# Row statistics of a layer norm moved from VectorE to ScalarE for three of four chunks

## What was changed

For the first three chunks the row statistics no longer come from VectorE's two batch-norm instructions. ScalarE makes them in two passes over the same PSUM tile: `row_means` sums each row of four 128x128 parts with its accumulator and scales the sums to the negative mean, `row_squares` sums the squares of the rows less the mean. `rstd_of`, `scale_of`, `normed` and the shift stand at later slots. The last chunk keeps its former statistics. In the diff the declarations of the three small tiles and three semaphores are left out.

```diff
...
@@ -1045,10 +1051,34 @@
                     n, slot = b % BLOCKS * NE4, b * NE4 % S_RING
                     A(carry[:, n:n + NE4], s_sb[:, slot:slot + NE4, T - 1], ACT.Copy).then_inc(s_carry_done, 1)
 
+            def row_means(g):
+
+                act.wait_ge(s_out_ps, g + 1)
+                for j in range(TT):
+                    A(junk[:, j, :], m_ps[:, 0, j * P:(j + 1) * P], ACT.Identity, accum_out=msum[:, j:j + 1]).then_inc(s_msum_ready, 1)
+                act.wait_ge(s_msum_ready, TT * (g + 1))
+                if g > 0:
+                    act.wait_ge(s_shift_ready, g)
+                A(nmean[:], msum[:], ACT.Copy, scale=-1.0 / D_MODEL).then_inc(s_nmean_ready, 1)
+
+            def row_squares(g):
+
+                act.wait_ge(s_nmean_ready, g + 1)
+                for j in range(TT):
+                    A(junk[:, j, :], m_ps[:, 0, j * P:(j + 1) * P], ACT.Square, bias=nmean[:, j:j + 1], accum_out=vsum[:, j:j + 1]).then_inc(s_vsum_ready, 1)
+
+            def spread_of(g):
+
+                if g == NCH - 1:
+                    act.wait_ge(s_mv_done, TT)
+                    return mv[:, :, 1], 1.0
+                act.wait_ge(s_vsum_ready, TT * (g + 1))
+                return vsum[:], 1.0 / D_MODEL
+
             def rstd_of(g):
 
-                act.wait_ge(s_mv_done, TT * (g + 1))
-                A(lnv[:], mv[:, :, 1], ACT.Ln, scale=1.0 + EPS, bias=epsq_ap).then_inc(s_lnv_ready, 1)
+                var, unit = spread_of(g)
+                A(lnv[:], var, ACT.Ln, scale=(1.0 + EPS) * unit, bias=epsq_ap).then_inc(s_lnv_ready, 1)
                 act.wait_ge(s_lnv_ready, g + 1)
                 A(rstd[:], lnv[:], ACT.Exp, scale=-0.5).then_inc(s_rstd_ready, 1)
 
@@ -1068,10 +1098,10 @@
 
             def scale_of(g):
 
-                act.wait_ge(s_mv_done, TT * (g + 1))
+                var, unit = spread_of(g)
                 if g > 0:
                     act.wait_ge(s_q_ready, g)
-                A(lnw[:], mv[:, :, 1], ACT.Ln, bias=eps_ap).then_inc(s_lnw_ready, 1)
+                A(lnw[:], var, ACT.Ln, scale=unit, bias=eps_ap).then_inc(s_lnw_ready, 1)
                 act.wait_ge(s_lnw_ready, g + 1)
                 if g > 0:
                     act.wait_ge(s_t1_ready, g)
@@ -1098,10 +1128,10 @@
                 (3, 1, lambda g: res_copy(g, 0)), (4, 1, lambda g: res_copy(g, 1)), (9, 0, lambda g: y_start(H * g) if g > 0 else None),
                 (12, 1, silu), (15, 1, xdbl_copy), (15, 1, lambda g: bc_part(g, 0)), (17, 1, lambda g: softplus_in(g, 0)),
                 (17, 1, lambda g: bc_part(g, 1)), (18, 1, lambda g: softplus_log(g, 0)), (19, 1, lambda g: bc_part(g, 2)),
-                (19, -1, x_twice), (21, 1, lambda g: softplus_in(g, 1)), (22, 1, lambda g: softplus_log(g, 1)), (25, -1, mT_copy), (25, -1, rstd_of), (25, -1, scale_of),
-                (25, 0, lambda g: y_start(H * g + 1)), (27, -1, normed), (28, 2, rms_scale), (30, -1, alpha_exp), (31, -1, ratio_exp), (31, 2, hT_copy)]
+                (19, -1, x_twice), (21, 1, lambda g: softplus_in(g, 1)), (22, 1, lambda g: softplus_log(g, 1)), (24, -1, row_means), (25, -1, mT_copy), (25, -1, row_squares), (27, -1, rstd_of), (27, -1, scale_of),
+                (25, 0, lambda g: y_start(H * g + 1)), (28, -1, normed), (28, 2, rms_scale), (30, -1, alpha_exp), (31, -1, ratio_exp), (31, 2, hT_copy)]
             pieces_last = [
-                (2, -1, x_twice), (9, 0, lambda g: y_start(H * g)), (11, -1, rstd_of), (11, -1, mT_copy), (11, -1, scale_of), (13, -1, normed),
+                (2, -1, x_twice), (9, 0, lambda g: y_start(H * g)), (11, -1, row_means), (11, -1, mT_copy), (12, -1, row_squares), (13, -1, rstd_of), (13, -1, scale_of), (15, -1, normed),
                 (15, -1, alpha_exp), (16, -1, ratio_exp), (20, 0, x_twice), (25, 0, lambda g: y_start(H * g + 1))]
             act.dma_start(small_sb[:], small).then_inc(s_small_in, 16)
             ln_exp()
@@ -1272,7 +1302,7 @@
                 for j in range(TT):
                     V.bn_stats(st[:, j, :], m_ps[:, 0, j * P:(j + 1) * P]).then_inc(s_st_done, 1)
                 for j in range(TT):
-                    dve.wait_ge(s_st_done, TT * g + j + 1)
+                    dve.wait_ge(s_st_done, j + 1)
                     V.bn_aggr(mv[:, j, :], st[:, j, :]).then_inc(s_mv_done, 1)
 
             def shift(g):
@@ -1280,7 +1310,10 @@
                 dve.wait_ge(s_rstd_ready, g + 1)
                 if g > 0:
                     dve.wait_ge(s_x1_ready, g)
-                V.scalar_tensor_tensor(out=nmr[:], in0=mv[:, :, 0], scalar=-1.0, in1=rstd[:], op0=ALU.mult, op1=ALU.mult).then_inc(s_shift_ready, 1)
+                if g == NCH - 1:
+                    V.scalar_tensor_tensor(out=nmr[:], in0=mv[:, :, 0], scalar=-1.0, in1=rstd[:], op0=ALU.mult, op1=ALU.mult).then_inc(s_shift_ready, 1)
+                else:
+                    V.tensor_tensor(nmr[:], nmean[:], rstd[:], ALU.mult).then_inc(s_shift_ready, 1)
 
             def best_of(g):
 
@@ -1396,8 +1429,8 @@
                                 w_u[:, h * P:(h + 1) * P].unsqueeze(1).to_broadcast([P, D_CONV, P]), ALU.mult).then_inc(s_w_uk_ready, 1)
 
             pieces = [
-                (21, -1, stats), (23, -1, shift), (26, -1, route_tokens), (30, -1, rank_tokens), (31, -1, make_alpha)]
-            pieces_last = [(9, -1, stats), (11, -1, shift), (13, -1, route_tokens), (17, -1, make_alpha), (17, -1, rank_tokens)]
+                (25, -1, shift), (26, -1, route_tokens), (30, -1, rank_tokens), (31, -1, make_alpha)]
+            pieces_last = [(13, -1, shift), (13, -1, route_tokens), (17, -1, make_alpha), (17, -1, rank_tokens)]
 
             dve.wait_ge(s_small_in, 16)
             dve.wait_ge(s_aneg_ready, 1)
```

More of the change, by code:

```diff
@@ L182, in fused_mamba_routed_ffn @@
         mv = sb("mv", [P, TT, 2])
+        msum = sb("msum", [P, TT])
+        nmean = sb("nmean", [P, TT])
+        vsum = sb("vsum", [P, TT])
         lnv = sb("lnv", [P, TT])
@@ L321, in fused_mamba_routed_ffn @@
         s_mv_done = sem("mv_done")
+        s_msum_ready = sem("msum_ready")
+        s_nmean_ready = sem("nmean_ready")
+        s_vsum_ready = sem("vsum_ready")
         s_lnv_ready = sem("lnv_ready")
```

## The computation

```python
def _layernorm(x, axis=-1, eps=1e-05):
    m = jnp.mean(x, axis=axis, keepdims=True)
    v = jnp.var(x, axis=axis, keepdims=True)
    return (x - m) / jnp.sqrt(v + eps)
...
h = x * jax.lax.rsqrt(jnp.mean(x * x, axis=-1, keepdims=True) + eps) * norm_w
u, res = jnp.split(h @ in_w, 2, axis=-1)
u = silu(causal_conv(u))
dt, Bm, Cm = jnp.split(u @ x_proj_w, [64, 80], axis=-1)
delta = softplus(dt @ dt_w + dt_b)
s_t = exp(delta * A) * s_t-1 + (delta * u) * Bm          # a scan over the tokens
y = ((s_t * Cm).sum(n) + u * D) * silu(res)
mamba = y @ out_w + x
x = _layernorm(x + mamba)                                # the norm that is changed
eid = argmax(x @ centroids.T); alpha = sigmoid(sum(x * centroids[eid]))
xn = (x - mu) * rsqrt(var + EPS)                         # mu, var: rows of x again
out = x + alpha * (relu((xn * ln_g[eid] + ln_b[eid]) @ w1[eid] + b1[eid]) @ w2[eid] + b2[eid])
out = _layernorm(x + ffn(x))
```

## The kernel as it stood

| what | value |
|---|---|
| median of 3 runs | 337.81 us (337.21 to 339.08) |
| profiled execution: time, span | 337.5 us, 335.5 us |
| VectorE (DVE) busy | 268.4 us, 80% |
| GpSimd (POOL) busy | 236.1 us, 70% |
| TensorE (PE) busy | 229.0 us, 68% |
| ScalarE (ACT) busy | 215.1 us, 64% |
| scan stage 52 to 256 us: DVE, POOL, ACT, PE busy | 202.76, 193.79, 140.13, 131.34 us of 204 |

### Profiler output for the unedited kernel

One profiled execution on the slowest core, in us unless ns is written; L12 is line 12 of the kernel. 1 busy time (PEld: TensorE's weight loads), 2 busy tenths in 40 slices (PEclk: granted clock), 3 DMA queues, 4 the chain that ended last, 5 costly groups with the idle time before them and its releaser, 6 DMA issues. The chain is left out here.

```text
span 335.5 us, 4446 instructions
## 1 busy us (share of the span) xinstructions
PE 229.0 (68%) x1069; PEld 115.5 (34%) x1069; DVE 268.4 (80%) x426; ACT 215.1 (64%) x491; POOL 236.1 (70%) x157
## 2 busy tenths in 40 slices
PE   3894476783695769469577644783254989899990
PEld 2331121110221126122114310531021478799990
DVE  1312769999999999999999999999999473466661
ACT  5649346988755996964899754446252266587761
POOL 0400248999999997998999998989897241544443
PEclk9997579755589758759895955585558768999996
DMA  5406994039349229317503924920067906899800
GB/s 176 135 7 184 201 222 145 10 54 217 105 123 214 49 36 221 121 63 203 145 8 67 233 76 141 215 54 0 16 184 243 321 27 182 262 347 338 271 20 8
DMA packets 26314, 47.34 MB, mean 141 GB/s; under 512 B 3608, under 2 KB 8966, under 8 KB 26289
## 3 DMA queue, kind: packets, MB, share of 16 engines
q1 hardware_dynamic: 24672, 44.64, 48.6%
q0 software_dynamic: 1472, 2.41, 2.2%
q10 hardware_dynamic: 144, 0.02, 0.0%
HBM read 24.67 MB, written 6.06 MB: 92 GB/s over the span
## 5 line engine op out<-in xcount | busy, mean ns | idle before, releaser
L1589 POOL TENSOR_TENSOR cs<-s_sb,c_rep 128x1024 f32<-128x1024 f32 x63 | 147.6, 2356 | 39.6 <-DVE s_sb L1247 37.2
L1039 ACT ACTIVATE dA_ps<-delta_x,a_neg 128x512 f32<-128x512 f32 x128 | 85.7, 683 | 52.1 <-DVE s_sb L1247 46.6
L1247 DVE TENSOR_TENSOR_SCAN s_sb<-dA_ps,carry,dbu 128x512 f32<-128x512 f32 x64 | 77.3, 1263 | 0.2
L1247 DVE TENSOR_TENSOR_SCAN s_sb<-dA_ps,dbu 128x512 f32<-128x512 f32 x64 | 74.0, 1204 | 0.9 <-ACT dA_ps L1039 0.3
L1223 DVE TENSOR_TENSOR dbu<-du_x,b_ps 128x1536 f32<-128x1536 f32 (+1 forms) x31 | 56.7, 1830 | 2.3 <-PE b_ps L749 2.3
L773 PE MATMUL y_ps<-cs,const_sb 128*32 128x512 f32 x256 | 48.9, 827 | 4.6 <-POOL cs L1589 3.4
L749 PE MATMUL b_ps<-bc_parts,selb 96*128 96x512 bf16 x32 | 15.9, 497 | 48.6 <-DVE dbu L1223 47.2
L1648 POOL DMA_INDIRECT out<-late,conv x23 | 22.6, 984 | 31.0 <-DVE late L1480 27.9
L623 PE MATMUL m_ps<-conv,w_uk 128*128 128x512 f32 x64 | 34.2, 666 | 4.8 <-ACT conv L948 4.8
L1577 POOL TENSOR_TENSOR dbu<-du_x,b_rep 128x512 f32<-128x512 f32 x25 | 31.9, 1275 | 0.4 <-DMA du_x<-early 0.4
L749 PEld LDWEIGHTS b_ps<-bc_parts,selb 96*128 96x128 bf16 x32 | 3.4, 106 | 77.4 <-DVE dbu L1223 58.4
(11 more groups left out here) (198 smaller groups left out, 377.4 us busy)
## 6 DMA issues: line engine op xcount, KB each, us to landing
early<-in_w_pack SPq DMA_DIRECT2D x23, 515.0 KB, 5.0
delta_x<-early SPq DMA_DIRECT2D x32, 256.0 KB, 4.8
du_x<-early SPq DMA_DIRECT2D x32, 256.0 KB, 5.2
b_rep<-bc_dram SPq DMA_DIRECT2D x16, 256.0 KB, 3.3
c_rep<-bc_dram SPq DMA_DIRECT2D x16, 256.0 KB, 3.4
xs_dram<-zrow SPq DMA_DIRECT2D x8, 393.0 KB, 5.5
conv<-xs_dram SPq DMA_DIRECT2D x23, 65.5 KB, 4.3
x_sb<-in_x SPq DMA_DIRECT2D x4, 256.0 KB, 3.5
```

The source lines that it names most:

```text
L1039: A(dA_ps[:, G % DA_RING, :], delta_x[:, h, e, :], ACT.Exp, scale=a_neg[:, n:n + 1]).then_inc(s_dA_ready, 1)
L1247: V.tensor_tensor_scan(s_sb[:, G % S_RING, :], dA_ps[:, G % DA_RING, :], dbu[:, b % 2, e, :], init, ALU.mult, ALU.add).then_inc(s_scan_don ...
L1589: G_.tensor_tensor(cs[:, o:o + 2, :], s_sb[:, i:i + 2, :], c_rep[:, q, :].unsqueeze(1).to_broadcast([P, 2, T]), ALU.mult).then_inc(s_cs_po ...
```

## Measured

Run time went up by 0.6%.

The changed kernel takes 340.02 us (median of 20 runs, 336.23 to 342.12) against 337.07 us (20 runs, 335.61 to 340.31): 1.006 times the time before, 95% interval 1.0031 to 1.0089. It is slower by about 2 us by that ratio. The ratio is that of the means of the fast runs, 339.57 and 337.55 us (two of the 20 runs after, 341.70 and 342.12 us, fell in a slower state), and so it is smaller than the quotient of the medians.

The account below looks back on a forecast made before the run. The prediction took VectorE to set the pace inside the scans, busy for 202.76 of 204 us. Gains of 0 + 0.7 + 0.9 = 1.6 us over the three chunks gave 336.3 us, range 334.6 to 338.7 us.

Parts of the forecast that it names:

- Three blocks of statistics: In the scans, VectorE loses three blocks of 1.12 us, 3.4 us at most, all on the path that sets the end.
- VectorE's shift waits for the inverse deviation: First chunk: inverse deviation at about 137 us, VectorE waits, next scan starts near 137.1 instead of 138.01 us.
- Both passes of ScalarE: Per chunk, some 1.8 us a pass, 3.9 us with the mean's scaling; first hidden in a hole, second not.
- the squares of the RMS norm: First chunk: some 3 us on ScalarE make slot 29's decay late, so the remaining 0.9 us goes too.
- The second and third chunk: They lack the first chunk's RMS norm squares on ScalarE and should keep about 0.7 and 0.9 us.
- The other side: First two chunks: ScalarE's 3.9 us fall behind the mT copy, VectorE loses about 1 us each, 339.8 us; slower by over 0.5%: 0.16.

## Looking back

### Why the prediction was wrong

The main cause of the slower time: behind the removed statistics VectorE came to the shift (`nmr`, negative mean times inverse deviation, a 128x4 product of two SBUF tiles) while GpSimd was inside its own products, and the shift was held until a GpSimd operation ended, 1.16, 0.37 and 4.36 us instead of 0.14, 0.51 and 0.61. That cost 4.98 us net, a wait of 0.33 us for the inverse deviation included, more than the 3.32 us that the statistics gave. The same shift with one tile operand, at the same slot of VectorE, took 0.58, 0.58 and 0.57 us, and the kernel took 336.12 us, 0.9959 times the time before (0.9914 to 1.0005), where the two forms with two tiles, a tensor_tensor and a scalar_tensor_tensor, gave 1.006 (1.0031 to 1.0089) and 1.0079 (1.0040 to 1.0118). That 336.12 us lies near the forecast of 336.3 is luck in part: in that kernel a later two-tile operation of VectorE waited in its turn and took 1.85 us more than before.

The shifts of the kernel before, from VectorE's timeline, and from GpSimd's the two products that the second and third of them met:

```profile
133.94 0.14 DVE L1283 SCALAR_TENSOR_TENSOR nmr<-mv,rstd 128x4 f32<-128x4 f32 x1
188.81 0.51 DVE L1283 SCALAR_TENSOR_TENSOR nmr<-mv,rstd 128x4 f32<-128x4 f32 x1
224.52 0.61 DVE L1283 SCALAR_TENSOR_TENSOR nmr<-mv,rstd 128x4 f32<-128x4 f32 x1
...
188.03 1.26 POOL L1577 TENSOR_TENSOR dbu<-du_x,b_rep 128x512 f32<-128x512 f32 x1
222.75 2.35 POOL L1589 TENSOR_TENSOR cs<-s_sb,c_rep 128x1024 f32<-128x1024 f32 x1 [0.90 <-PE y_ps L773]
```

The steps of the prediction, each in short:

- Three blocks of statistics of 1.12 us, 3.4 us at most, come off the path: right. Matched instructions move up by 1.12, 1.09 and 1.11 us at the three places.
- VectorE's shift waits for the inverse deviation, at about 137 us in the first chunk, and the next scan follows 0.1 us later: this is the step that failed. In the first chunk the inverse deviation was there at 134.99 us, and the shift waited for it only once, 0.33 us in the second chunk. In the last chunk the inverse deviation was ready at 223.45 and the shift, issued at 226.73, lasted until 231.09. It was priced as a 0.1 us operation, although the kernel before already had two shifts of 0.51 and 0.61 us beside one of 0.14. Each of those two ended with a GpSimd product (189.32 and 189.29 us, 225.13 and 225.10), and at the short one GpSimd was idle. The trace of the kernel before held these rows.
- Both passes of ScalarE cost 3.9 us per chunk: too dear. The first took 1.15 us, the second 1.37, the mean 0.11, 2.6 us in all. And they are not what made the kernel slower: with both left out it took 339.72 us, 1.0094 times the time before (1.0055 to 1.0133).
- In the first chunk the squares of the RMS norm make the decay of the scan in slot 29 late, and that eats what is left: the wait came, 0.43 us in the trace, and with the shift it turned the gain of that chunk into a loss of 0.42 us. The passes did not make it: with both left out it was 0.43 us again, while ScalarE stood idle for 2.45 us until the shift was done. In both kernels the normed rows, the squares of the RMS norm and that decay stand behind the shift on ScalarE. With the one-tile shift, which was not held, the wait was 0.72 us, and with the shift on ScalarE 1.62 us.
- The second and third chunk keep 0.7 and 0.9 us: they lost 0.32 and 2.62 us. The second lost 1.16 us at the gate, VectorE's product with the sum over states, which waited for TensorE; that wait came too with the statistics left on VectorE and only the shift moved. The third lost its gain and 2.62 us more in the shift. (The sum of 1.6 us off 337.81 gives 336.2 us; the forecast says 336.3, which changes nothing.)
- The other side is reached by ScalarE's passes making VectorE run out of decays, 339.8 us: the time was near by luck, the mechanism another. VectorE's scans waited for decays for 0.8 us in all. The forecast had no rival in which VectorE waits for GpSimd.

The Trainium skill, page "SBUF — State Buffer", section "Who interferes with whom", says that a VectorE instruction with two SBUF inputs contends with a GpSimd instruction that reads SBUF. Its section "Summary: rules for kernel authors" says that the second one to issue blocks until the first is done. The traces agree on the contention: the form with one tile operand does not wait (0.57 us), both forms with two do (4.36 and 4.36 us). They differ on the end of the wait: in the last chunk the shift was not let in when the GpSimd product that it met ended, at 227.40, but two products and a 0.19 us operation later, at 231.07.

Taking the shift off VectorE did not bring the 3.4 us either. With the shift on ScalarE the changed kernel took 336.84 us (1.0004, 0.9969 to 1.0039), because VectorE then came sooner to its next sum of two SBUF tiles, and that 128x8 operation took 2.77 us instead of 0.32, and because the wait in slot 29 grew to 1.62 us. With the shift on ScalarE and the statistics left on VectorE the kernel took 335.53 us (0.9968, 0.9932 to 1.0004). So no form tried of the moved statistics is clear of the kernel before.

Open stays why a two-tile operation is let in at some ends of GpSimd's products and not at others: the shifts of the kernel before got in at the first end that they met, the one in the last chunk after the change passed three. What set TensorE's clock around the gate of the second chunk is open as well: in the seven traces of this case it was granted between 0.50 and 0.70 from 180 to 185 us, the kernel before had the highest value and no wait there, and the two lowest values stand beside the two longest waits, 1.08 us each.

### What to carry to other kernels

A small operation can be long where it stands: before pricing it by its size, compare its shortest and longest duration in the trace, and look at what the other engine does when the long ones end. Work taken off an engine moves everything behind it to other moments, and what was let through at once may then meet a busy neighbour; a two-tile product on VectorE beside a GpSimd that multiplies without pause is such a place, and the form with one tile and a scalar per partition avoided it here. A wait of this kind stood in no list of waits here: it was inside the duration of the operation.

### What the runs showed of the hardware

A VectorE operation on 128x4 numbers took 4.36 us (4.31 to 4.36 in the three kernels with a two-tile shift there) beside GpSimd products that followed each other without a gap, and ended within 0.03 us of the last of them, when GpSimd had nothing left to do because the scans stood still. The waits view shows nothing for that shift; its 0.3 us for the three shifts together is the second one's wait for the inverse deviation. ScalarE's sum of a 128x128 part from PSUM with its accumulator came every 0.25 us, the sum of squares with a bias every 0.34 us.
